# Adding x in PSUM, a fifth product buffer, a later last clamp, and two DMA queues in a two-layer convolution and motif fold

**Profiler page.** One profiled execution on the slowest core, in us unless ns is written; L12 is line 12 of the kernel. 1 busy time (PEld: TensorE's weight loads), 2 busy tenths in 40 slices (PEclk: granted clock), 3 DMA queues, 4 the chain that ended last, 5 costly groups with the idle time before them and its releaser, 6 DMA issues.

```text
span 1333.2 us, 11570 instructions
## 1 busy us (share of the span) xinstructions
PE 790.4 (59%) x3126; PEld 408.7 (31%) x3126; DVE 1164.1 (87%) x1419; ACT 815.7 (61%) x645; POOL 475.3 (36%) x501
## 2 busy tenths in 40 slices
PE   0668099997055555655507752999950655555554
PEld 0223044443033333333303321444420333333332
DVE  5788799979699998999758887999796999989995
ACT  0452355356299987899513524652644998979993
POOL 2446240040154453455115443302203454435540
PEclk9989599999579998999858885999985899989997
DMA  7078500002333337334931883000133333453354
GB/s 297 0 216 227 131 0 0 0 37 126 147 86 98 91 106 197 93 106 110 332 116 50 212 239 74 0 1 0 73 145 115 90 96 95 129 161 107 94 145 111
DMA packets 22699, 148.40 MB, mean 111 GB/s; under 512 B 5776, under 2 KB 6672, under 8 KB 17808
## 3 DMA queue, kind: packets, MB, share of 16 engines
q1 hardware_dynamic: 12592, 96.02, 23.3%
q0 software_dynamic: 10080, 52.08, 13.5%
HBM read 90.68 MB, written 57.02 MB: 111 GB/s over the span
## 4 chain that ended last, share of the span: by engine, by line
DVE 35%; PE 26%; issue 15%; DMA 13%; ACT 6%; POOL 2%; DVEq 2%; SPq 0%; ACTq 0%; POOLq 0%
DVE work L386 11%; PE banks L1238 11%; PE banks L1202 8%; DMA work<-factors,where 7%; PE banks L1274 4%; DVE work L1027 4%; PE banks L1251 3%; DVE act_a L1134 3%; DVE work L1122 3%; DVE shared L1014 2%; DVE work L1126 2%; DVE shared L979 2%; DMA convolved<-shared 2%; ACT shared L781 2%; ACT work L779 2%
## 5 line engine op out<-in xcount | busy, mean ns | idle before, releaser
L386 DVE SCALAR_TENSOR_TENSOR work<-work,weight,shared 128x2016 f32<-128x2016 f32 (+2 forms) x252 | 398.9, 1610 | 40.2 <-POOL work L649 31.3
L636 POOL DMA_INDIRECT work<-factors,where x126 | 253.3, 2010 | 399.9 <-DVE work L386 242.0
L805 ACT ACTIVATE work<-work 128x2016 int16<-128x2016 f32 x168 | 315.0, 1876 | 100.1 <-DVE work L386 100.1
L1274 PE MATMUL banks<-work,by_half 128*128 128x336 f16 x1008 | 190.6, 330 | 293.5 <-DVE work L1122 171.7
L1027 DVE CUSTOM_DVE_ANT_1 work<-shared 128x4418 uint8<-128x4418 f32 (+2 forms) x56 | 266.9, 4821 | 0.1
L809 ACT ACTIVATE work<-work 128x2016 f16<-128x2016 int8 x112 | 211.1, 1884 | 3.6
L1274 PEld LDWEIGHTS banks<-work,by_half 128*128 128x128 f16 x1008 | 92.3, 104 | 386.1 <-DVE work L1122 204.5
L1274 PE MATMUL banks<-work,by 128*128 128x336 f16 x1008 | 184.7, 323 | 0.0
L1238 PE MATMUL banks<-shared,ident 128*128 128x470 f32 x240 | 111.8, 548 | 51.3 <-DVE shared L979 40.7
L1274 PEld LDWEIGHTS banks<-work,by 128*128 128x128 f16 x1008 | 104.2, 103 | 54.1
L589 POOL TENSOR_TENSOR shared<-shared,work 128x512 f32 (+1 forms) x72 | 92.0, 1281 | 76.8 <-DVE work L919 76.8
(11 more groups left out here) (160 smaller groups left out, 964.9 us busy)
## 6 DMA issues: line engine op xcount, KB each, us to landing
factors<-shared SPq DMA_DIRECT2D x8, 2352.0 KB, 7.0
convolved<-shared SPq DMA_DIRECT2D x4, 2560.0 KB, 7.5
shared<-in_x_dram SPq DMA_DIRECT2D x2, 4608.0 KB, 19.0
convolved<-shared SPq DMA_DIRECT2D x8, 1024.0 KB, 4.8
first_layer<-act_a SPq DMA_DIRECT2D x6, 1008.0 KB, 11.4
out_dram<-act_a SPq DMA_DIRECT2D x6, 1008.0 KB, 11.4
act_a<-convolved SPq DMA_DIRECT2D x4, 1176.0 KB, 10.2
act_a<-convolved SPq DMA_DIRECT2D x2, 2352.0 KB, 16.3
```

The costliest lines, as they stand in the source:

```text
L386: eng.scalar_tensor_tensor(out=pt[:, m % NBUF, k0:k1 + 1, :], in0=wins, scalar=weight[:, j:j + 1], in1=f, op0=ALU.mult, op1=ALU.mult).then ...
L636: pool.indirect_dma_start(nb[:, n % NSLOT, at:at + size], None, kept[L].rearrange("p (e o) -> (p e) o", o=1), IndirectOffsetOnAxis(where[: ...
L805: act.activation(first.bitcast(I16), pt[:, m % NBUF].rearrange("p k e -> p (k e)"), ACT.Copy, bias=-0.5, scale=2.0).then_inc(s_q, 1)
L1274: ins = pe.matmul(banks[:, 2 * c + h, 0:HB], lhs[:, :], part.bitcast(F16)[:, at:at + HB], start=(K * ki + k == 0 and lhs is by_half), stop ...
```

**Starting point.**

| what | value |
|---|---|
| median time | 1333.76 us |
| profiled execution, its own time / span | 1334.96 / 1333.2 us |
| VectorE (DVE) busy | 1164.1 us, 87% |
| ScalarE (ACT) busy | 815.7 us, 61% |
| TensorE (PE) busy | 790.4 us, 59% |
| GpSimd (POOL) busy | 475.3 us, 36% |
| ScalarE copy of 128x512 f32 out of PSUM (line 692), mean | 597 ns |
| last write of convolved rows of layer 1, in the chain at 130.03 us | 12.41 us |
| writes of 1024 KB of convolved rows, median from issue to landing | 4.8 us |

**Computes.**

```python
x = x + _L0_conv_ref(_gn(x), ...)   # kern = x @ w + b; out = sum over taps and channels
x = x + _L1_conv_ref(_gn(x))
x = x + _L2_conv_ref(_gn(x), ...)
x = x + _L3_conv_ref(_gn(x))
...
# _L1_conv_ref: 16 groups of 4 channels, 3 x 3 windows: 36 elements, 9 motifs of 4
gram = jnp.einsum('bgjcl,bgjdl->bgjcd', motif, motif)
d2 = sq[..., :, None] + sq[..., None, :] - 2.0 * gram
nn_idx = jnp.argmin(jnp.where(eye, jnp.inf, d2), axis=-1)
u_max = jnp.max(nn_idx, axis=-1)
c_max = jnp.sum(nn_idx == u_max[..., None], axis=-1)
motif_nn = jnp.take_along_axis(motif, u_max[..., None, None], axis=3)
term = jnp.floor(motif * motif_nn * c_max[..., None, None] / Cg)
out_ser = motif * batch_mask + term
# each of the 9 shifts of out_ser is added back at its place (fold)
```

**Modification.** x is added by TensorE: after a channel's last item, two constant rows of `less` take the offset off and an identity matmul adds x; ScalarE then copies PSUM to x's place (`summed`). The product buffers are five and go round over the chunks. ScalarE takes the high bytes of six items a chunk (every second one) and VectorE of the other six; before it was eight and four. The clamps that stood ahead of the logic stand behind it. Writes of the convolved rows are issued by ScalarE, reads by SyncE. The stored factors are laid out by channel first. The chunk loops of VectorE, ScalarE and TensorE are unrolled.

```diff
@@ -40,7 +40,7 @@
 GR = CH + K - 1
 GT = GR * W + 4
 NSLOT = 3
-NBUF = 4
+NBUF = 5
 ITEMS = CG * K
 OUT_AFTER = (2, 5)
 LAG = 2
@@ -65,6 +65,8 @@
 BY = 1024.0
 ONE = 0x6400
 OFFSET = KK * (BY / 2 + (BY + HIGH) * 128)
+LESS = (4624.0, 5780.0)
+assert P * sum(LESS) == OFFSET
 
 
 def elem(i):
@@ -163,7 +165,7 @@
 STRIPS = 4
 WORK = 13120
 
-HIGH_ACT = [m for m in range(ITEMS) if m % K != K - 1]
+HIGH_ACT = [m for m in range(ITEMS) if m % 2]
 HIGH_VEC = [m for m in range(ITEMS) if m not in HIGH_ACT]
 LAST_C = [elem(CG * j + CG - 1)[0] for j in range(NJ)]
 NTILE = NCH * NJ
@@ -174,7 +176,7 @@
 def offset(i):
 
     c, ki, kj = elem(i)
-    return float(c * FA + ki * W + kj)
+    return float(c * P * FA + ki * W + kj)
 
 
 
@@ -292,6 +294,8 @@
         later_image = sb("later_image", [P, 1])
         by_half = sb("by_half", [P, P], F16)
         by_128 = sb("by_128", [P, P], F16)
+        less = sb("less", [P, len(LESS), P], F16)
+        ones = sb("ones", [P, HB], F16)
         cover = sb("cover", [P, 5, 3])
         all_nine = sb("all_nine", [P, P])
 
@@ -383,12 +387,12 @@
             tile = nb[:, j % NSLOT, (K - 1 - ki) * W + K - 1 - k1:(K - 1 - ki) * W + K - 1 - k1 + CW]
             wins = bass.AP(tile.tensor, tile.offset, [tile.ap[0], (1, cnt), tile.ap[-1]])
             f = shared[:, bass.ds(t * CW + (m // K) * FA, CW)].unsqueeze(1).to_broadcast([P, cnt, CW])
-            eng.scalar_tensor_tensor(out=pt[:, m % NBUF, k0:k1 + 1, :], in0=wins, scalar=weight[:, j:j + 1], in1=f,
+            eng.scalar_tensor_tensor(out=pt[:, (t * ITEMS + m) % NBUF, k0:k1 + 1, :], in0=wins, scalar=weight[:, j:j + 1], in1=f,
                                      op0=ALU.mult, op1=ALU.mult).then_inc(s_p, 1)
 
-        def halves_of(m):
-
-            return [pt[:, m % NBUF].rearrange("p k e -> p (k e)")[:, n * K * CW // 2:(n + 1) * K * CW // 2]
+        def halves_of(t, m):
+
+            return [pt[:, (t * ITEMS + m) % NBUF].rearrange("p k e -> p (k e)")[:, n * K * CW // 2:(n + 1) * K * CW // 2]
                     for n in range(2)]
 
         def conv_group(pair, g):
@@ -455,28 +459,23 @@
                     sp.dma_start(in_group(half, n)[:, c0:c1, start:end],
                                  by_group(middle[L])[n, :, c0:c1, at + start:at + end]).then_inc(s_toa, 16)
 
-                write(sp, L, 0, 0)
-                write(sp, L, 0, 1)
                 for k, place in enumerate(BELOW_XN):
                     sp.wait_ge(s_mid[0][k], 16 * (L + 1))
                     read(0, *place)
-                write(sp, L, 0, 2)
+                sp.wait_ge(s_add, CRED_ADD + CONVS * L + NCR)
                 for place in AFTER_XN:
                     read(0, *place)
                 sp.wait_ge(s_mid[0][2], 16 * (L + 1))
                 read(0, 1, 0, CG, UP_TO, FA)
-                write(sp, L, 1, 0)
-                write(sp, L, 1, 1)
                 sp.wait_ge(s_mid[1][0], 16 * (L + 1))
                 read(1, 0, 0, CG, 0, FA)
-                write(sp, L, 1, 2)
                 sp.wait_ge(s_mid[1][1], 16 * (L + 1))
                 read(1, 1, 0, CG, 0, UP_TO)
                 sp.wait_ge(s_mid[1][2], 16 * (L + 1))
                 read(1, 1, 0, CG, UP_TO, FA)
                 for c in range(CG):
                     sp.wait_ge(s_clamp, CG * L + c + 1)
-                    sp.dma_start(kept[L][:, c * FA:(c + 1) * FA], shared[:, c * FA:(c + 1) * FA]).then_inc(s_kept[c], 16)
+                    sp.dma_start(kept[L][c], shared[:, c * FA:(c + 1) * FA]).then_inc(s_kept[c], 16)
 
                 chunks = CRED_XADD + CG * NCH * L
                 sp.wait_ge(s_xadd, chunks + CG)
@@ -536,6 +535,9 @@
             pool.memset(chanavg[:, :], 0.0)
             pool.memset(togroup[:, :, :], 0.0)
             pool.memset(eps[:, :], EPS)
+            pool.memset(ones[:, :], 1.0)
+            for n, value in enumerate(LESS):
+                pool.memset(less[:, n, :], -value)
 
 
             for half in range(HALVES):
@@ -549,9 +551,9 @@
                 pool.memset(steps[:, 0, j:j + 1], first - second)
                 pool.memset(steps[:, 1, j:j + 1], second - third)
                 pool.memset(steps[:, 2, j:j + 1], third)
-            link(pool.iota(where[:, :], [[CW, NCH], [0, NJ]], base=-EDGE * W, channel_multiplier=CG * FA))
+            link(pool.iota(where[:, :], [[CW, NCH], [0, NJ]], base=-EDGE * W, channel_multiplier=FA))
             link(pool.iota(first_image[:, :], [[0, 1]], base=0, channel_multiplier=1))
-            link(pool.iota(where[:, 0:NJ], [[0, NJ]], base=0, channel_multiplier=CG * FA))
+            link(pool.iota(where[:, 0:NJ], [[0, NJ]], base=0, channel_multiplier=FA))
             pool.affine_select(out=ident[:, :], in_=ident[:, :], compare_op=ALU.not_equal, fill=1.0, base=0,
                                pattern=[[-1, P]], channel_multiplier=1)
 
@@ -634,7 +636,7 @@
                     pool.wait_ge(s_p, CRED_P + NG * (NCH * L + (n - NSLOT) // NJ) + LAST_OF_J[(n - NSLOT) % NJ] + 1)
                     at, size = (EDGE * W + EDGE, EDGE_RUN) if t == 0 else (EDGE, EDGE_RUN if t == NCH - 1 else RUN)
                     pool.indirect_dma_start(nb[:, n % NSLOT, at:at + size], None,
-                                            kept[L].rearrange("p (e o) -> (p e) o", o=1),
+                                            kept[L][0:LAST_C[j] + 1].rearrange("c p (e o) -> (c p e) o", o=1),
                                             IndirectOffsetOnAxis(where[:, n:n + 1], 0)).then_inc(s_near[n % NSLOT], 16)
 
                 def margins(n):
@@ -692,6 +694,12 @@
                     act.activation(ssum[:, u % STEPS, :], banks[:, 2 * (u % STEPS) + 1, :], ACT.Copy,
                                    scale=float(C)).then_inc(s_ss, 1)
 
+                def copied(n, at, r):
+                    copy_sums(at, r)
+                    for k in range(2):
+                        if r == OUT_STEPS[k] + 2:
+                            write(act, L, n, k)
+
                 sd(4 * L)
                 act.wait_ge(s_rstd, 4 * L + 1)
                 if L:
@@ -699,18 +707,21 @@
                 norm(0, *SHARE_C[0])
                 for n in range(NPAIR):
                     at = CONVS * L + NCR * n
+                    if n:
+                        write(act, L, n - 1, 2)
                     with act.Fori(0, STEADY // STEPS) as q:
                         for u in range(STEPS):
                             copy_sums(q * STEPS + at, u)
                     for r in range(STEADY, VAR_AT[n] + 1):
-                        copy_sums(at, r)
+                        copied(n, at, r)
                     sd(4 * L + n + 1)
                     if n == 0:
                         act.wait_ge(s_rstd, 4 * L + 2)
                     for k, r in enumerate(range(VAR_AT[n] + 1, NCR)):
                         if n == 0:
                             norm(1, *portion(*SHARE_C[1], k))
-                        copy_sums(at, r)
+                        copied(n, at, r)
+                write(act, L, NPAIR - 1, 2)
                 sd(4 * L + 3)
                 act.wait_ge(s_ab, 3 * (L + 1))
                 act.wait_ge(s_toa, 16 * READS_A * (L + 1))
@@ -798,19 +809,30 @@
                         inside(TERM_STEP * c + k)
                     sign(c)
 
-                def chunk(t):
+                def summed(t, c):
+
+                    act.wait_ge(s_pe, t * ITEMS + (ITEMS * NCH * L + CRED_PE + K * (c + 1)))
+                    rows = act_a[:, bass.ds(t * CW + c * FA, CW)].rearrange("p (h e) -> p h e", h=2)
+                    act.activation(rows, banks[:, 2 * c:2 * c + 2, 0:HB], ACT.Copy).then_inc(s_xadd, 1)
+
+                def chunk(t, first_chunk):
                     for m in range(ITEMS):
-                        first, second = halves_of(m)
+                        c, rest = divmod(m - LAG - 4, K)
+                        if rest == 0 and (c >= 0 or not first_chunk):
+                            summed(t if c >= 0 else t - 1, c % CG)
+                        first, second = halves_of(t, m)
                         products_done(act, t, L, LAST_OF_M[m])
-                        act.activation(first.bitcast(I16), pt[:, m % NBUF].rearrange("p k e -> p (k e)"), ACT.Copy,
+                        act.activation(first.bitcast(I16), pt[:, (t * ITEMS + m) % NBUF].rearrange("p k e -> p (k e)"), ACT.Copy,
                                        bias=-0.5, scale=2.0).then_inc(s_q, 1)
                         if m in HIGH_ACT:
                             act.wait_ge(s_q, t * ITEMS + (ITEMS * NCH * L + m + 1))
                             act.activation(second.bitcast(F16), first.bitcast(I8)[:, 1::2], ACT.Copy,
                                            bias=BY + HIGH).then_inc(s_high, 1)
 
-                with act.Fori(0, NCH) as t:
-                    chunk(t)
+                for t in range(NCH):
+                    chunk(t, t == 0)
+                summed(NCH - 1, CG - 2)
+                summed(NCH - 1, CG - 1)
 
         @block.vector
         def _(dve):
```

(40 more changed lines are left out.)

**Predicted.** VectorE was taken to bound the fold loop. From 1333.8 us, 32 us for the loops, 22 us for their starts and 4 us for the convolution's queue were subtracted, giving about 1276 us; range 1258 to 1297 us.

**Outcome.** Change in run time: -2.6%.

The changed kernel takes 1298.76 us (1296.46 to 1301.72) against 1334.13 us: a ratio of 0.9735, 95% interval 0.9712 to 0.9758, or 35 us less. The spans of the two profiled executions are 1333.2 and 1297.9 us, 35.3 us apart, so the traces can be set against each other.

The account below looks back on a forecast made before the run.

Parts of the forecast that it names:

- VectorE's work: Fold loop: VectorE loses four additions of x, 3.4 us, gains about 1.4 us for high bytes; net 2.0 us shorter a chunk.
- The copy out of PSUM: Fold loop: ScalarE gains four PSUM copies a chunk, estimated at 0.75 us each, 3.0 us together.
- The loop's sum of 32 us: Both fold loops: 2.3 us saved a chunk, 32 us for 14 chunks.
- The buffer's own share: Fold loop: the fifth product buffer removes most of VectorE's few waits for TensorE, 0.3 us a chunk, 4 us in all.
- room for them: Fold loop: TensorE gets six more matmuls a channel, an estimated 1.3 us, and has room.
- The start of the loop, 11 us a layer: Ahead of the loop: products start when the clamp ends, 9.5 us; second tile's wait drops 1.5 us; 22 us in both layers.
- The queues, 4 us: Convolution: the last write took 12.41 us behind reads on one queue; its own queue may give 2 us a layer.
- The way to a slower kernel: Fold loop: ScalarE's new waits for TensorE close a ring with VectorE's products; unrolled program starves engines; +56 us, 1364 us; slower 0.04.
- That unrolling is even: Chunk loops: unrolling drops loop ends but brings more instruction loads; taken as even.

**Why the prediction was right in direction and wrong in size.**

**The cause of the gain.** The kernel became 35 us faster (1334.1 to 1298.8 us) because VectorE, which bounds the fold loop, has 13.1 and 13.6 us less to do in the two loops, because a fifth product buffer keeps it from waiting for TensorE (6.0 and 6.3 us before, none after), and because the loops start some 5 us earlier each, with the last clamp behind the logic. Adding x in PSUM, with half of the high bytes on VectorE, and the fifth buffer only work together. With x put back on VectorE and the old share of high bytes the kernel took 1315.9 us; with x in PSUM and four buffers it took 1336.3 us, above the kernel before; with both undone, 1321.7 us. Moving x and moving high bytes were not parted.

**The direction held; the size did not.** 1276 us was forecast, with a range from 1258 us, and 1298.8 us lies above its upper end, 1297 us. 58 us were forecast and 35 us came: the loops gave 8.5 us less than forecast, their starts 12.2 us less and the queues 4 us less, and 2.0 us came that no term had, from a transfer behind the first loop.

**VectorE's work: right.** The forecast was 2.0 us less a chunk. Measured: 13.1 and 13.6 us over seven chunks, 1.9 us a chunk. The copy out of PSUM was taken as 0.75 us and measured 0.711 us.

**The loop's sum of 32 us: too large by 8.5 us.** It was 9.5 and 14.0 us. The buffer's own share was undersized, 0.3 us a chunk or 4 us, where the waits for TensorE that vanished were 12.3 us. What was left out weighed more. After VectorE's last instruction 4.5 us remain in each layer in which TensorE and ScalarE finish: the constant and identity matmuls take 0.57 + 1.13 = 1.7 us a channel, not 1.3, and those of the last two channels are on the path. The forecast gave TensorE room for them, and at the end of the loop it has none. And the waits for a gathered tile grew by 4.0 us in layer 1: one gather was in flight for 17.30 us beside the stores of the layer's output, where the gather waited for at that place before took 13.89 us. With the clamp put back, or the last store of factors held back, the gather waited for there took 12.96 and 12.95 us and the loop was 4.8 and 3.9 us shorter, so this loss hangs on when the gather meets the stores.

**The start of the loop, 11 us a layer: the step that failed most.** The forecast took it that products can start when the last clamp ends, since the logic and the first gather run while VectorE waits for ScalarE, and that the wait for the second tile gets shorter. The first product came at 356.4 us instead of 365.0, 1.5 us behind the clamp. The wait for the second tile grew, from 0.48 to 4.16 us: the clamp's end also starts the 2352 KB store of the last channel of factors, and the gather landed with it, at about 363.2 us. The second product started at 363.7 us instead of 368.6, 4.9 us earlier and not 11. With that store held back until the third tile had landed, the wait went from 4.16 to 0.48 us in both layers and the kernel took 1290.2 us. So the store is shown to be the cause of that wait. With the clamp put back ahead of the logic the kernel took 1304.2 us, so the move brings 5.5 us net: in layer 1 the loop ends at the same time with either order, by the longer wait for a tile told above.

**The queues, 4 us: nothing to speak of came.** The last write of convolved rows of layer 1 and the read behind it, in the chain of the kernel before and then of the kernel after:

```profile
130.03 12.41 DMA convolved<-shared
142.46 11.28 DMA act_a<-convolved
...
129.98 15.60 DMA convolved<-shared
145.60 7.65 DMA act_a<-convolved
```

With the writes on ScalarE's queue the write took longer and the read less; together 23.69 us before and 23.25 us after, and in layer 2 23.85 and 23.31 us. The Trainium skill says so in "DMA: Bandwidth & Descriptors", under "Issuing engines are not separate DMA queues": transfers started by several engines run on the same 16 DMA engines and interleave, and only the time to initiate them is saved. This trace agrees, within 0.4 us in layer 1 and 0.5 us in layer 2. No run changed the queues alone.

**The way to a slower kernel** that was named, a ring of waits between ScalarE, TensorE and the products, was priced at +56 us in the loops. With five buffers it did not close: products never wait for TensorE. With four buffers they waited 19.9 us in layer 1, but not by that ring, as ScalarE waited for TensorE only 0.2 us there before the last copy, and no wait of TensorE for ScalarE shows: the products stood behind the matmuls that add x, which free their buffer. That unrolling is even was not tried alone. With four buffers and x on VectorE, but the chunks unrolled, the kernel took 1321.7 us, 12.5 us below the kernel before; its loops were 1.4 and 2.1 us shorter, and the rest came ahead of them. So unrolling cost nothing that shows; how the rest parts between the clamp, the queues and the layout of the stored factors stays open.

**What to carry to other kernels.**

Work that moves to the engine at the end of a ring of buffers holds the buffers longer, so the buffers must be counted anew: the same edits cost 14.7 us with four and brought 17.2 us with five. When a change lets a transfer start earlier, list what else is released at the same moment; here a large store that the next three tiles did not need held up a small gather, and with the store put behind three gathers the kernel was 8.5 us faster, 7.4 us of it at the starts of the loops. And a sum over a loop is not complete without its end, where the engine that had room all along is the last one to finish.

**What the runs showed of the hardware.**

A GpSimd indirect DMA instruction took 0.95 us with VectorE free and 4.55 us beside VectorE's clamp, which has two f32 operands in SBUF; it ended at 355.70 us, 0.8 us after the clamp. The Trainium skill tells of this in "SBUF — State Buffer", under "SBUF: two separate sides": GpSimd and VectorE share a pair of ports, and the loser of an exclusive lock waits out the whole instruction. The trace agrees in the shape: the slow instruction began 1.3 us after the clamp did. It was not what made VectorE wait for the second tile, since with the store held back the instruction was as slow and the wait 0.48 us.

The second gather took 12.04 us from its start, beside its slow instruction and the 2352 KB store. With the store held back, the gather in flight when it was issued was that of the fourth tile, and took 7.54 us in layer 1. In the kernel before, the first gather was issued 4.6 us behind that store and landed in 4.46 us. TensorE's granted clock in the loop was 0.93 and 0.94 before and 0.96 after, with 1232 matmuls instead of 1008.
